# Second attention of a two-layer fp32 kernel: the first two transposed probability blocks stand around the fourth head's scores

### Which function is being tuned?

```python
q = rmsnorm(x @ Wq.T)      # 32 heads of 128, 4 for each of 8 key heads
k = rmsnorm(x @ Wk.T)      # 8 key heads
v = x @ Wv.T
scores = einsum("bkgqd,bksd->bkgqs", qg, k) / sqrt(128)
bias = where(rel > 0, -1e30, slope * rel)          # causal, with ALiBi
attn = softmax(scores + bias)
out = einsum("bkgqs,bksd->bkgqd", attn, v) @ Wo.T
```

### What does the change do?

In even slots key block 0 of the slot's own probabilities is transposed, split and stored after the third head's scores instead of after the output projection, and key block 1 after the fourth head's scores. Blocks 2 and 3, where there are any, stay where they were. Every engine follows the same list: ScalarE copies block 0 between the exponentials of heads 1 and 2, and block 1 between those of heads 2 and 3; VectorE subtracts block 0 between the score read-outs of heads 2 and 3, and block 1 after head 3's. Both also come ahead of the dequantisation item `DA`. The odd slots' list is as before. No work is added or taken away.

```diff
         put("IV", when=s2)
         head(2, "S")
         head(1, "EX", "NR")
+        keys(0)
         head(3, "S")
         head(2, "EX", "NR")
+        keys(1)
         put("QN", when=s2)
         put("WO", when=n > 0)
         head(3, "EX", "NR")
         ffn(0, 1, 2, 3)
         put("DA")
-        keys(*range(nk))
+        keys(*range(2, nk))
```

### What does the profiler show before the change?

The page is one execution under the profiler, slowest core; times in us unless marked ns, Lnnn a source line. Parts: engine busy times, 40 slices in busy tenths (PEclk is TensorE's granted clock), DMA queues, the critical chain, the costliest instruction groups (busy, mean ns, idle before and its releaser), DMA issues.

```text
span 1647.5 us, 25765 instructions
## 1 busy us (share of the span) xinstructions
PE 1484.6 (90%) x7580; PEld 1139.2 (69%) x7580; DVE 1013.5 (62%) x1831; ACT 867.2 (53%) x2168; POOL 616.9 (37%) x930
## 2 busy tenths in 40 slices
PE   4989986679999998999999899999989999789997
PEld 3843332568777876877777777787878777667775
DVE  5575445456776676677676676767776777641322
ACT  3114453356666665666666566666665656532221
POOL 5000002453444444354443444544453534323242
PEclk9976597799999999999999999999999999899998
DMA  4000002210101002011010101101010010132230
GB/s 157 1 1 1 1 1 83 79 39 1 53 31 36 28 27 67 9 46 45 22 40 21 61 19 36 61 6 53 31 35 27 14 53 18 42 103 75 64 118 36
DMA packets 32233, 67.59 MB, mean 41 GB/s; under 512 B 3361, under 2 KB 7585, under 8 KB 32082
## 3 DMA queue, kind: packets, MB, share of 16 engines
q1 hardware_dynamic: 32082, 65.79, 12.5%
HBM read 55.82 MB, written 9.96 MB: 40 GB/s over the span
## 4 chain that ended last, share of the span: by engine, by line
PE 56%; issue 11%; DVE 9%; ACT 4%; POOL 3%; DMA 0%; DVEq 0%; POOLq 0%; ACTq 0%
PE T L1579 6%; PE T L1876 5%; PE T L1581 5%; PE T L1580 5%; PE S L1579 4%; PE S L1581 4%; PE S L1580 4%; PE VB L1581 4%; PE VB L1579 4%; PE VB L1580 4%; PE WB L1579 3%; PE WB L1580 3%; PE WB L1581 3%; DVE R L1287 3%; PE T L1784 1%
## 5 line engine op out<-in xcount | busy, mean ns | idle before, releaser
L731 POOL TENSOR_TENSOR RI<-SM,C 128x1 f32<-128x1 f32 x256 | 154.5, 603 | 508.5 <-ACT PB L977 507.4
L1382 DVE CUSTOM_DVE_ANT_0 PB<-S,REL,SLC 128x128 f32<-128x128 f32 (+7 forms) x256 | 205.5, 815 | 90.5 <-PE S L1581 84.0
L977 ACT ACTIVATE PB<-PB,NM 128x128 f32<-128x128 f32 (+7 forms) x256 | 198.8, 777 | 91.1 <-DVE NM L1382 86.9
L1287 DVE TENSOR_TENSOR R<-T,R 128x512 fp32r<-128x512 f32 x288 | 196.9, 688 | 60.8 <-ACT R L1035 42.9
L1035 ACT ACTIVATE R<-T 128x512 fp32r<-128x512 f32 x288 | 170.4, 594 | 116.9 <-PE T L1876 116.3
L732 POOL TENSOR_SCALAR PB<-PB,RI 128x128 f32<-128x128 f32 (+7 forms) x256 | 198.7, 776 | 46.8 <-POOL RI L731 40.5
L1876 PE MATMUL T<-C,PB 128*128 128x128 f32 x1152 | 180.1, 279 | 38.6 <-DVE R L1287 26.8
L1876 PEld LDWEIGHTS T<-C,PB 128*128 128x128 f32 x1152 | 133.5, 141 | 86.4 <-DVE R L1287 45.9
L956 ACT ACTIVATE JUNK<-WB 128x128 bf16<-128x128 f32 x256 | 67.3, 277 | 100.0 <-PE WB L1581 100.0
L1579 PE MATMUL T<-R 128*128 128x512 f32 (+1 forms) x278 | 115.0, 414 | 3.7 <-DVE R L1499 1.4
L1579 PE MATMUL S<-R 128*128 128x512 f32 (+4 forms) x296 | 111.3, 376 | 4.2 <-DVE R L1248 1.7
(11 more groups left out here) (208 smaller groups left out, 3770.9 us busy)
## 6 DMA issues: line engine op xcount, KB each, us to landing
RAW<-w SPq DMA_DIRECT2D x86, 256.0 KB, 2.7
PB<-dequantised SPq DMA_DIRECT2D x20, 512.0 KB, 3.6
DQ<-codes SPq DMA_DIRECT2D x16, 352.0 KB, 3.5
DQ<-absmax SPq DMA_DIRECT2D x16, 352.0 KB, 3.0
dequantised<-DQ SPq DMA_DIRECT2D x16, 352.0 KB, 2.3
PB<-x SPq DMA_DIRECT2D x16, 256.0 KB, 3.3
x_scratch<-PB SPq DMA_DIRECT2D x8, 256.0 KB, 3.1
PB<-x_scratch SPq DMA_DIRECT2D x8, 256.0 KB, 4.7
```

The costliest lines, as they stand in the source:

```text
L731: ch.link(e.tensor_tensor(RI[:, k:k + 1], SM[:, k:k + 1], C[:, C_EXP + 5:C_EXP + 6], ALU.pow))
L977: e.activation(pb(m, a, 0, L), pb(m, a, 0, L), ACT.Exp, scale=-1.0, bias=NM[:, k:k + 1], accum_out=SM[:, k:k + 1]).then_inc(exp_done, 1)
L1287: e.tensor_tensor(r(o + 512, 512), bank[:, :], rf(o, 512), ALU.subtract).then_inc(t_free, 1)
L1382: e.tensor_tensor_reduce(out=pb(m, a, 0, L), in0=bank[:, 0:L], in1=REL[:, TOK - L:TOK], scale=SLC[:, a:a + 1], scalar=3.0e38, op0=ALU.add, ...
```

### How fast was the old version?

| | |
|---|---|
| median of 3 runs | 1630.65 us (1628.26 to 1647.95) |
| the profiled execution | 1649.34 us, span 1647.5 us |
| TensorE matmul (PE) busy | 1484.6 us, 90% |
| VectorE (DVE) busy | 1013.5 us, 62% |
| ScalarE (ACT) busy | 867.2 us, 53% |
| GpSimd (POOL) busy | 616.9 us, 37% |
| granted TensorE clock, mean | 0.942; 0.96 to 1.00 in the windows between 300 and 1400 us |
| 700 to 900 us: PE, DVE, ACT busy | 189.84, 141.19, 129.15 of 200 us |
| a score matmul of 128x384 with others of its kind ahead of it | 0.34 us |

### Did it help?

Faster: a run takes 2.3% less time than it did.

| | before | after |
|---|---|---|
| median, 10 runs each | 1638.04 us (1626.84 to 1664.10) | 1611.82 us (1587.75 to 1636.03) |
| ratio after to before | | 0.977, 95% interval 0.9708 to 0.9832 |
| span of the profiled execution | 1647.5 us | 1597.2 us |

A forecast was written before the change was run, and what follows sets the result against it. The prediction took TensorE to bound the kernel in the slots, busy for 190 of 200 us. Waits of 35 us less losses of 4 and 4 gave 27 us, so 1631 - 27 = 1604 us, range 1588 to 1625.

The forecast's parts named there:

- the four costliest kinds: TensorE waits between short PSUM items after the output projection: 17.5 + 10.1 + 8.2 + 8.0 = 43.8 us.
- the price of a wait: In one even slot, 0.34 us before the second transposed block and 0.95 before q's transpose; 35 us over 32 even slots.
- matmuls behind a transpose: Matmul behind a transpose takes 0.42 us instead of 0.34; up to two more such places a slot, some 4 us lost.
- the transpose of q waiting on its scaling: VectorE comes 0.7 to 1.3 us later to q's scaling and the projection's read-out; q's transpose waits, some 4 us lost.
- The rival: From the experiments: blocks gained by coming ahead of DA on VectorE and ScalarE, 0.9 to 1.5 us a slot; no chance given.
- The way to the other side: Read-outs delay maxima and exponentials; scores and q's transpose wait, 1.5 us in each of 32 slots, giving 1625 to 1652 us.

### Why was the prediction right, and what it mis-sized?

**The main cause.** Ahead of the change, in slots with long score rows (the even ones), TensorE ran the output projection, the transposed blocks and the transpose of q behind one another in two PSUM banks. Each had to wait until the one two places before had been read out, a transposed block by ScalarE (0.6 us) and then VectorE (0.7 us). The change puts the first two blocks where the fourth head's scores and the projection, which use TensorE for 1.1 to 2.9 us each, stand between one use of a bank and the next. The stretch from the first to the last transpose of q, which holds all slots but the last two, fell from 1100.2 to 1060.7 us, and 34.6 of these 39.5 us are idle time of TensorE. That the placing does it is shown by two runs: with both blocks directly behind each other ahead of the projection the stretch was 1103.0 us, no gain at all, because the projection then waited 1.4 to 1.7 us for block 0's bank in the slots with two or more blocks. With only the first block moved it was 1072.5 us.

**What bounds the kernel.** The prediction said that only TensorE's idle time could be won. The busy times of VectorE and ScalarE in the stretch fell by less than 5 us each (766.1 to 761.6 and 691.8 to 689.0), and the stretch by 39.5. TensorE's busy time fell too, by 4.9 us, though the same matmuls ran; the reason is the next point but one.

**Where the waits were.** The prediction took 43.8 us of waits from the four costliest kinds between 300 and 1400 us, and put 32 on even slots and 12 on odd ones. Sorted by slot, the timeline gives 35 and 9. So the split was about right. It left out a fifth kind, 3.3 us in 7 waits of the transpose of q for the projection's read-out in the slots with one block, which the change removed too.

**The size.** Forecast were 27 us of gain and 1604 us. The ratio of 0.977 gives 38 us, and the stretch 39.5 us. The time came nearer (1611.82 us) partly because it was counted from 1631 us, the median of three executions, where that of ten was 1638. The term that failed was the price of a wait, which the prediction took from the idle time that the profile prints in brackets. In the kernel before, in a slot with two blocks, block 0 stands at

```profile
809.34 0.60 PE L1876 MATMUL T<-C,PB 128*128 128x128 f32 x4
```

and block 1 began at 810.28 us, 0.94 us later, where 0.35 us is the distance with no wait. So this wait cost 0.59 us, and its idle time was given as 0.34. The next, to the transpose of q at 811.89 us, cost 1.61 - 0.35 = 1.26 us, with 0.95 given. The difference, 0.25 and 0.31 us, is booked as busy: four transposes have 0.60 us of busy time, of which 0.35 is seen when work follows at once. It is why TensorE's busy time fell by 4.9 us though no matmul was removed and the prediction expected it to rise by 4. The Trainium skill, "TensorE: Matmul & The Clock Gate", section "Step-by-step: what each phase is for", says that the drain of one matmul overlaps the fill of the next, so that a single one costs more than one in a stream. The rows here agree with it, at 0.25 us.

Priced from start to start, the waits of one round of eight slots before the change were 2.10 us in the slot with one block, 1.85 with two, 1.77 with three and 1.64 with four, 7.4 us in sum. Over eight rounds that is 59 us, an estimate from one round in the middle of the stretch; the prediction had 35.

**The losses.** The prediction allowed 8 us, 4 for matmuls behind a transpose and 4 for the transpose of q waiting on its scaling. Worked out in the same way they were 2.7 us a round, 21 us in all, and most of them in places that it did not name:

- The projection still waited for block 0's bank, 0.16, 0.26 and 0.34 us in the slots with two, three and four blocks, 6 us in all. It began 0.05 to 0.15 us after VectorE's subtraction had ended in every such slot of the stretch, and the profile prints no idle time for it. The prediction held that the fourth head's scores are longer than the two read-outs; they took 1.31 us with two blocks and 1.05 with four, against 0.6 + 0.7 us, and VectorE had a score maximum of 0.9 to 1.15 us ahead of the subtraction.
- The transpose of k waited 0.5 us in the slot with one block, and 0.7 us in that with three, 10 us in all. The second is new: block 2's low part now stands behind the dequantisation's multiplication on VectorE. With that item put behind the blocks the wait went, and the stretch fell by another 5.5 us.
- Matmuls behind a transpose cost some 6 us.
- The transpose of q did not wait on its scaling.

Waits less losses give 7.4 - 2.7 = 4.7 us a round, which is what the distances between the transposes of q show, and 38 us in eight rounds. So the forecast of 27 us was nearer than its parts: it priced the waits 24 us too low and the losses 13 us too low. That these two errors went against each other is luck.

**The rival.** The blocks also moved ahead of the dequantisation (item `DA`), which the prediction did not name. Moving that item alone, with the blocks left behind the projection, made the stretch 10.9 us shorter, and 13.8 us without the first two slots, which ran at a lower clock there (0.9865 of the time before, interval 0.9743 to 0.9987). It can account for about a third of the gain at most.

**The way to the other side.** That the scores' maxima and exponentials would be delayed until TensorE waits for them did not happen: the waits of the scores for their banks' read-out were 0.4 us before and 1.0 us after, between 300 and 1400 us, and 0.6 of the 1.0 is a wait in the last slots which the kernel before has too, behind 1400 us. The other half of it, a late scaling of q, was seen only with both blocks side by side ahead of the projection, at 0.94 us in the slots with one block.

### What carries over to other kernels?

Where several short products share two PSUM banks, write down for each item how long its read-out takes on the other engines and what stands between it and the next user of its bank. Put long work that uses other banks there, one block at a time; two blocks side by side ahead of the long work gained nothing here. A wait costs the distance from start to start less the undisturbed distance, here 0.25 to 0.31 us more than the idle time that the profile prints, and a wait of 0.16 to 0.34 us had none printed at all. When an effect is 2% and the noise of a whole run is as large, compare the stretch of the trace in which the change acts, and within it the distances that repeat: a mean clock of 0.99 in both stretches hid 3 us in one case here.

### What did the runs show of the hardware?

**The same code at either level of the clock.** The time ahead of the slots went from 296.1 to 340.5 us between kernels whose code there is the same. TensorE's instructions there were the same 1142 or 1143, and the granted clock went the other way, from 0.87 to 0.71. TensorE's idle time there was 67 to 68.5 us in all six traces; it is its busy time that went from 228 to 272 us. Between 140 and 160 us the kernel with the dequantisation item `DA` moved alone ran 123 matmuls at 1.00, which is the level of 2.4 GHz, and the kernel before 79 at 0.56, nearly the level of 1.2 GHz. Both had been at 0.50 from 105 to 130 us, with TensorE busy for 4.3 to 4.6 of each 5 us from 105 to 120 us, behind a pause between 100 and 105 us in which it was busy for 2.5 to 2.9 of 5. What decides which way it goes is not shown. This first part alone spreads the times by as much as the change does: the shortest slot stretch of all (1055.2 us) belongs to an execution of 1619.46 us, and a stretch of 1072.5 us to one of 1598.28 us. The Trainium skill, "TensorE: Matmul & The Clock Gate", section "What's actually happening", says that the same kernel can have different numbers of slow matmuls from run to run, which these rows bear out. It puts the penalty of the warm-up at a kernel's start under 1% of a typical span. What spread here is another stretch, since the clock was 0.98 to 1.00 in the first 100 us of every trace, and it spread the whole first part by 44 us, 2.7%.

**VectorE's multiplication and GpSimd's scaling do not run side by side.** VectorE's multiplication of two SBUF tiles of 128x704 took 0.88 us in one slot and 1.47 us in another, and GpSimd's scaling of 128x768 beside it 1.34 and 0.91 us. First the changed kernel with `DA` moved behind blocks 2 and 3, VectorE and then GpSimd:

```profile
849.66 0.88 DVE L1443 TENSOR_TENSOR DQ<-DQ 128x704 f32<-128x704 f32 x1
```

```profile
849.99 1.34 POOL L734 TENSOR_SCALAR PB<-PB,RI 128x768 f32<-128x768 f32 x1 [0.21 <-POOL RI L733]
```

The same two in the kernel after the change:

```profile
822.75 1.47 DVE L1443 TENSOR_TENSOR DQ<-DQ 128x704 f32<-128x704 f32 x1
```

```profile
822.58 0.91 POOL L734 TENSOR_SCALAR PB<-PB,RI 128x768 f32<-128x768 f32 x1 [0.21 <-POOL RI L733]
```

The one that began first kept its short time, and the other took 0.4 to 0.6 us longer. The other rows of the six traces show the same. Behind 300 us the multiplication stands 394 times with no GpSimd instruction beside it, and took 0.87 to 0.90 us each time. It stands 68 times begun at least 0.1 us into a scaling with at least 0.2 us of that left, and took 0.93 to 1.55 us: in all 68 rows its 0.88 us, and what was left of the scaling, less 0.13 to 0.15 us. So it got nowhere until the scaling had all but ended. In 57 rows the scaling began into a multiplication, and it grew in the same way, by what was left of the multiplication less 0.11 to 0.15 us. The Trainium skill, "GPSIMD Engine Reference", section "Specifications", says that GpSimd shares its SBUF interfaces with VectorE and contends with instructions that have two SBUF inputs. The rows agree: the multiplication has two such inputs. That the shared interface is the cause is the skill's statement; no run here took the second input away. In this kernel it makes most of the new wait behind the three-block slots: without the 0.59 us by which the multiplication was longer there, block 2's low part would have been there 0.59 us sooner, and the wait was 0.65 us from start to start. That is an estimate, since no run has it.
